# A selective-scan kernel with the engines' instruction lists in another order

**Profiler page.** How to read it: one execution, slowest core, us unless ns; L and a number is a source line. 1 busy time by engine, 2 the same in 40 slices (tenths; PEclk the granted TensorE clock), 3 DMA queues, 4 the chain that set the end, 5 groups by cost and what they waited for, 6 DMA issues and landing times. The chain is left out here.

```text
span 14539.7 us, 197681 instructions
## 1 busy us (share of the span) xinstructions
PE 12487.4 (86%) x51486; PEld 6366.1 (44%) x51486; DVE 12822.1 (88%) x7474; ACT 11112.3 (76%) x21526; POOL 12383.5 (85%) x4307
## 2 busy tenths in 40 slices
PE   7888888888888888888888888888888888888899
PEld 4444444444444444444444444444444444444767
DVE  3999999999999999999999999999999999998533
ACT  4888888888888888888888888888888888887211
POOL 2999999999999999999999999999999999997033
PEclk8999999999999999999999999999999999999799
DMA  4555554555455544555455554555555555554022
GB/s 104 152 156 153 156 151 149 154 150 156 150 157 157 153 150 149 155 149 157 150 161 152 153 150 149 155 150 156 152 159 152 153 150 149 154 152 143 24 64 56
DMA packets 827268, 2088.45 MB, mean 144 GB/s; under 512 B 101428, under 2 KB 382836, under 8 KB 827120
## 3 DMA queue, kind: packets, MB, share of 16 engines
q1 hardware_dynamic: 695216, 1686.51, 33.7%
q0 software_dynamic: 131280, 400.72, 14.7%
q10 hardware_dynamic: 720, 0.55, 0.0%
HBM read 1416.26 MB, written 286.41 MB: 117 GB/s over the span
## 5 line engine op out<-in xcount | busy, mean ns | idle before, releaser
L997 POOL TENSOR_TENSOR dbu<-dtu_rep,b_rep 128x1944 f32<-128x1944 f32 x2053 | 9183.0, 4478 | 861.0 <-DVE h L923 827.9
L923 DVE TENSOR_TENSOR_SCAN h<-ps,dbu 128x972 f32<-128x972 f32 x4103 | 8655.3, 2159 | 90.4 <-ACT ps L702 90.3
L702 ACT ACTIVATE ps<-dt_rep,A_cur 128x323 f32<-128x323 f32 x12312 | 5890.2, 520 | 1817.0 <-DVE h L923 1735.6
L528 PE MATMUL ps<-h,fold 128*32 128x486 f32 x16392 | 3888.8, 596 | 0.0
L931 DVE TENSOR_TENSOR h<-h,ps 128x1944 f32<-128x1944 f32 (+1 forms) x2050 | 3582.2, 1777 | 0.0
L598 PE MATMUL ps<-u_raw,w_cv 128*128 128x162 f32 (+7 forms) x8256 | 1830.0, 375 | 120.3 <-ACT u_raw L738 70.1
L1006 POOL TENSOR_TENSOR h<-h,c_rep 128x972 f32<-128x972 f32 x769 | 1916.9, 2493 | 0.0
L528 PEld LDWEIGHTS ps<-h,fold 128*32 128x32 f32 x16392 | 793.7, 111 | 2039.8 <-issue 2039.8
L598 PEld LDWEIGHTS ps<-u_raw,w_cv 128*128 128x128 f32 x8256 | 1340.1, 190 | 771.9 <-ACT u_pre L745 181.5
L571 PE MATMUL ps<-x_T,ident 96*96 x1024 | 399.9, 472 | 798.2 <-issue 429.9
L515 PE MATMUL ps<-c_rows,sel_c 16*128 16x324 f32 x2052 | 830.0, 484 | 230.2 <-DVE h L931 230.2
(11 more groups left out here) (184 smaller groups left out, 12316.3 us busy)
## 6 DMA issues: line engine op xcount, KB each, us to landing
dtu_rep<-dtu_rows SPq DMA_DIRECT2D x1028, 486.0 KB, 5.0
dt_rep<-dt_rows SPq DMA_DIRECT2D x1028, 486.0 KB, 6.1
b_rep<-b_rows SPq DMA_DIRECT2D x1028, 162.0 KB, 5.5
dt<-exp_x POOLq DMA_DIRECT2D x258, 486.0 KB, 4.5
dt<-dtu POOLq DMA_DIRECT2D x258, 486.0 KB, 4.4
dt<-u_pre POOLq DMA_DIRECT2D x257, 486.0 KB, 4.5
dt_rows<-dt SPq DMA_DIRECT2D x257, 486.0 KB, 2.7
dtu_rows<-dtu SPq DMA_DIRECT2D x257, 486.0 KB, 2.9
```

What stands on the lines that cost most here:

```text
L528: mm = pe.matmul(y_ps[32 * r:32 * r + 32, half, :], fold[:, :], flat(h, step)[:, half * YW:(half + 1) * YW], start=(s < NR), stop=(s == la ...
L702: ins = act.activation(decay[s % 2][:, it * L + 1:(it + 1) * L], dt_rep[:, s % NR, it, 1:L], ACT.Exp, scale=A_cur[:, it * N + s:it * N + s ...
L923: dve.tensor_tensor_scan(flat(h, s), decay[s % 2], flat(dbu, s), 0.0, ALU.mult, ALU.add).then_inc(s_scan, 1)
L997: pool.tensor_tensor(steps(dbu, s, 2), steps(dtu_rep, r, 2), each(b_rep[:, q, :], 2), ALU.mult).then_inc(s_dbu, 1)
```

**Starting point.**

| | before |
|---|---|
| median of three runs | 14520.77 us (14516.92 to 14521.1) |
| profiled execution, its own time | 14541.47 us |
| span of the profiled execution | 14539.7 us |
| VectorE (DVE) busy | 12822.1 us, 88% of the span |
| TensorE (PE) busy | 12487.4 us, 86% |
| GpSimd (POOL) busy | 12383.5 us, 85% |
| ScalarE (ACT) busy | 11112.3 us, 76% |
| mean granted TensorE clock | 0.975 of full speed |

**Computes.**

```python
def causal_conv(u, w, b):
    uc = jnp.swapaxes(u, 1, 2)
    y = lax.conv_general_dilated(uc, w, (1,), [(K - 1, 0)], ..., feature_group_count=I)
    return jnp.swapaxes(y + b[None, :, None], 1, 2)

def selective_scan(u, dt, A, Bm, Cm, Dp):
    def step(h, inp):
        u_t, dt_t, B_t, C_t = inp
        dA = jnp.exp(dt_t[:, :, None] * A)
        h = dA * h + (dt_t * u_t)[:, :, None] * B_t[:, None, :]
        y = jnp.einsum('bin,bn->bi', h, C_t)
        return (h, y)
    ...
    return jnp.moveaxis(ys, 0, 1) + u * Dp

def mamba_layer(x, p):
    in_w, cw, cb, xp_w, dtw, dtb, a_log, dp, ow, nw = p
    h = rmsnorm(x, nw)
    xz = jnp.einsum('blh,ch->blc', h, in_w)
    u, z = jnp.split(xz, 2, axis=-1)
    u = jax.nn.silu(causal_conv(u, cw, cb))
    proj = jnp.einsum('bli,ci->blc', u, xp_w)
    dt_r, Bm, Cm = (proj[..., :R], proj[..., R:R + N], proj[..., R + N:])
    dt = jax.nn.softplus(jnp.einsum('blr,ir->bli', dt_r, dtw) + dtb)
    A = -jnp.exp(a_log)
    y = selective_scan(u, dt, A, Bm, Cm, dp)
    y = y * jax.nn.silu(z)
    return x + jnp.einsum('bli,hi->blh', y, ow)
```

**Modification.** The same operations are put in another order on every engine: TensorE, ScalarE, VectorE, GpSimd and the queue that issues the DMAs (SyncE). The decays, scans and sums of a unit now run in the order 0 to 15. On TensorE the sums 12 and 14 stand together ahead of the second z projection; before, 14 stood ahead of it and 12 behind it. The gate still waits for the sum that is last in TensorE's list, which is now 14. TensorE's second u projection, broadcast 1 of C, ScalarE's copy of the first u half and decay 7, VectorE's scan 6 and product 2, and GpSimd's input product 8 and product 3 move over the unit's border from the end of one pass of the loop to the start of the next; GpSimd's last addition for dt (`ge_add` 2) moves the other way. The wait of TensorE ahead of the loop and one final count are adapted.

```diff
--- before.py
+++ after.py
@@ -332,12 +332,12 @@
 
 DEEP = 4
 
-EXPS = (1, 0, 3, 2, 5, 4, 6, 7, 8, 9, 10, 11, 13, 12, 15, 14)
-SCANS = (1, 0, 3, 2, 4, 5, 6, 7, 8, 9, 10, 11, 13, 12, 15, 14)
+EXPS = (0, 1, 2, 3, 4, 5, 6, 7, 8, 9, 10, 11, 12, 13, 14, 15)
+SCANS = (0, 1, 2, 3, 4, 5, 6, 7, 8, 9, 10, 11, 12, 13, 14, 15)
 INPUTS = (0, 2, 4, 6, 8, 10, 12, 14)
 PRODUCTS = (0, 2, 6, 4, 8, 10, 13, 14)
 POOL_PRODUCTS = (3, 7, 12)
-SUMS = (0, 2, 4, 6, 8, 10, 14, 12)
+SUMS = (0, 2, 4, 6, 8, 10, 12, 14)
 
 ALONE = (2, 3, 6, 7, 12, 13)
 SUMMED = 2
@@ -630,7 +630,7 @@
         def bank_before(u):
 
             if runs(u - 1, 3):
-                return s_ur, 2 * (u + 2) + 2
+                return s_ur, 2 * (u + 2) + 1
             if runs(u - 1, 4):
                 return s_lnss, u + 4
             return None
@@ -644,15 +644,18 @@
 
             v, q, on = pass_of(u, par)
             freed = bank_before(u)
+            if on[2]:
+                freed = te_u(pe, v[2], q[2], 1, freed)
+            if on[0]:
+                te_bcast(pe, v[0], q[0], 1)
+            if on[2]:
+                freed = te_conv(pe, v[2], 0, freed)
             if on[0]:
                 te_sum(pe, v[0], 2)
             if on[2]:
-                freed = te_conv(pe, v[2], 0, freed)
+                freed = te_conv(pe, v[2], 1, freed)
             if on[0]:
                 te_skip(pe, v[0], q[0])
-            if on[2]:
-                freed = te_conv(pe, v[2], 1, freed)
-            if on[0]:
                 te_bcast(pe, v[0], q[0], 2)
                 te_sum(pe, v[0], 4)
             if on[2]:
@@ -660,7 +663,6 @@
                 freed = te_dt(pe, v[2], 0, freed)
             if on[0]:
                 te_sum(pe, v[0], 6)
-                te_bcast(pe, v[0], q[0], 3)
             if on[2]:
                 freed = te_dt(pe, v[2], 1, freed)
             if on[0]:
@@ -668,27 +670,24 @@
             if on[4]:
                 freed = te_ss(pe, v[4], freed)
             if on[0]:
+                te_bcast(pe, v[0], q[0], 3)
                 te_sum(pe, v[0], 10)
             if on[2]:
                 freed = te_z(pe, v[2], q[2], 0, freed)
+            if on[0]:
+                te_sum(pe, v[0], 12)
+                te_sum(pe, v[0], 14)
+            if on[2]:
+                freed = te_z(pe, v[2], q[2], 1, freed)
             if on[1]:
                 te_bcast(pe, v[1], q[1], 0)
             if on[0]:
-                te_sum(pe, v[0], 14)
-            if on[2]:
-                freed = te_z(pe, v[2], q[2], 1, freed)
-            if on[0]:
-                te_sum(pe, v[0], 12)
                 freed = te_out(pe, v[0], 0, freed)
                 freed = te_out(pe, v[0], 1, freed)
-            if on[1]:
-                te_bcast(pe, v[1], q[1], 1)
             if on[3]:
                 freed = te_u(pe, v[3], q[3], 0, freed)
             if on[1]:
                 te_sum(pe, v[1], 0)
-            if on[3]:
-                freed = te_u(pe, v[3], q[3], 1, freed)
 
 
 
@@ -832,22 +831,25 @@
         def scalar_step(act, u, par):
 
             v, q, on = pass_of(u, par)
+            if on[2]:
+                se_ur(act, v[2], 0)
+            if on[0]:
+                se_decay(act, v[0], 7)
+            if on[2]:
+                se_ur(act, v[2], 1)
             if on[0]:
                 se_decay(act, v[0], 8)
-            if on[2]:
-                se_ur(act, v[2], 1)
+            if on[3]:
+                se_rstd(act, v[3])
+            if on[0]:
+                se_decay(act, v[0], 9)
+            if on[2]:
+                se_conv(act, v[2], 0)
+            if on[0]:
+                se_decay(act, v[0], 10)
+                se_decay(act, v[0], 11)
             if on[4]:
                 se_sq(act, v[4])
-            if on[0]:
-                se_decay(act, v[0], 9)
-            if on[3]:
-                se_weighted_x(act, v[3], q[3])
-            if on[0]:
-                se_decay(act, v[0], 10)
-            if on[2]:
-                se_conv(act, v[2], 0)
-            if on[0]:
-                se_decay(act, v[0], 11)
             act.preload_act_table_set(SILU_SET)
             if on[1]:
                 se_silu_z(act, v[1], q[1])
@@ -856,63 +858,60 @@
                 se_silu_u(act, v[2], q[2])
             act.preload_act_table_set(MAIN_SET)
             if on[0]:
+                se_decay(act, v[0], 12)
+            if on[2]:
+                se_xp(act, v[2])
+            if on[0]:
                 se_decay(act, v[0], 13)
             if on[2]:
-                se_xp(act, v[2])
-            if on[0]:
-                se_decay(act, v[0], 12)
-            if on[2]:
                 se_dt(act, v[2], 0)
             if on[0]:
+                se_decay(act, v[0], 14)
+            if on[2]:
+                se_dt(act, v[2], 1)
+            if on[0]:
                 se_decay(act, v[0], 15)
-            if on[4]:
-                se_copy_nw(act, v[4])
-            if on[0]:
-                se_decay(act, v[0], 14)
-            if on[2]:
-                se_dt(act, v[2], 1)
-            if on[1]:
-                se_copy_A(act, v[1])
             if on[2]:
                 se_exp_x(act, v[2])
             if on[4]:
                 se_log_ss(act, v[4])
             if on[1]:
-                se_decay(act, v[1], 1)
-            if on[3]:
-                se_copy_cb(act, v[3])
-            if on[2]:
+                se_copy_A(act, v[1])
+            if on[2]:
+                se_log(act, v[2])
                 se_one_plus(act, v[2])
             if on[1]:
                 se_decay(act, v[1], 0)
-            if on[2]:
-                se_log(act, v[2])
+                se_decay(act, v[1], 1)
+            if on[2]:
+                se_less(act, v[2])
                 se_z(act, v[2], 0)
+            if on[3]:
+                se_copy_cb(act, v[3])
+            if on[2]:
+                se_c_rows(act, v[2], q[2])
+            if on[1]:
+                se_decay(act, v[1], 2)
+            if on[2]:
+                se_z(act, v[2], 1)
             if on[1]:
                 se_decay(act, v[1], 3)
-                se_decay(act, v[1], 2)
-            if on[4]:
-                se_rstd(act, v[4])
-            if on[2]:
-                se_z(act, v[2], 1)
-                se_c_rows(act, v[2], q[2])
-                se_less(act, v[2])
-            if on[1]:
-                se_decay(act, v[1], 5)
             if on[0]:
                 se_out(act, v[0], 0)
             if on[1]:
                 se_decay(act, v[1], 4)
+            if on[4]:
+                se_copy_nw(act, v[4])
+            if on[1]:
+                se_decay(act, v[1], 5)
             if on[0]:
                 se_out(act, v[0], 1)
+            if on[4]:
+                se_weighted_x(act, v[4], q[4])
             if on[2]:
                 se_lost(act, v[2])
             if on[1]:
                 se_decay(act, v[1], 6)
-            if on[3]:
-                se_ur(act, v[3], 0)
-            if on[1]:
-                se_decay(act, v[1], 7)
 
 
 
@@ -954,34 +953,34 @@
 
             v, q, on = pass_of(u, par)
             if on[0]:
+                ve_product(dve, v[0], 2)
+                ve_scan(dve, v[0], 6)
                 ve_scan(dve, v[0], 7)
-                ve_product(dve, v[0], 6)
                 ve_scan(dve, v[0], 8)
                 ve_scan(dve, v[0], 9)
+                ve_product(dve, v[0], 6)
                 ve_product(dve, v[0], 4)
                 ve_scan(dve, v[0], 10)
                 ve_scan(dve, v[0], 11)
                 ve_product(dve, v[0], 8)
                 ve_product(dve, v[0], 10)
+                ve_scan(dve, v[0], 12)
                 ve_scan(dve, v[0], 13)
-                ve_scan(dve, v[0], 12)
+                ve_scan(dve, v[0], 14)
                 ve_scan(dve, v[0], 15)
-                ve_scan(dve, v[0], 14)
                 ve_product(dve, v[0], 13)
                 ve_product(dve, v[0], 14)
             if on[1]:
+                ve_scan(dve, v[1], 0)
                 ve_scan(dve, v[1], 1)
-                ve_scan(dve, v[1], 0)
             if on[0]:
                 ve_gate(dve, v[0], q[0])
             if on[1]:
+                ve_scan(dve, v[1], 2)
                 ve_scan(dve, v[1], 3)
-                ve_scan(dve, v[1], 2)
                 ve_product(dve, v[1], 0)
-                ve_product(dve, v[1], 2)
                 ve_scan(dve, v[1], 4)
                 ve_scan(dve, v[1], 5)
-                ve_scan(dve, v[1], 6)
 
 
 
@@ -1025,9 +1024,9 @@
         def gpsimd_step(pool, u, par):
 
             v, q, on = pass_of(u, par)
-            if on[1]:
-                ge_add(pool, v[1], 2)
-            if on[0]:
+            if on[0]:
+                ge_dbu(pool, v[0], 8)
+                ge_product(pool, v[0], 3)
                 ge_dbu(pool, v[0], 10)
             if on[1]:
                 ge_dtu(pool, v[1], q[1])
@@ -1035,23 +1034,22 @@
                 ge_dbu(pool, v[0], 12)
                 ge_product(pool, v[0], 7)
```

(100 more changed lines are left out.)

**Forecast.** VectorE sets the scan stage's pace: a 51.04 us unit loses the 3.0 us gate wait, regains 0.6 us idle and becomes 48.65 us. Over 256 units that is 610 us less: 13,910 us, range 13,760 to 14,250.

**Outcome.** Faster: a run takes 5.4% less time than it did.

| | before | after |
|---|---|---|
| median | 14520.94 us (4 runs) | 13737.46 us (4 runs, 13728.83 to 13739.52) |
| ratio to before | | 0.9459, interval 0.9443 to 0.9476 |
| VectorE busy | 12822.1 us, 88% | 12798.7 us, 93% |
| TensorE busy | 12487.4 us, 86% | 12220.8 us, 89% |
| GpSimd busy | 12383.5 us, 85% | 12370.2 us, 90% |

The change saved 783 us. The windows view of the kernel after, the same stretch as the earlier trace rows: length, busy time of TensorE, its weight loads, VectorE, ScalarE and GpSimd, granted clock, DMA share, GB/s.

A forecast was written before the change was run, and what follows sets the result against it.

The forecast's parts named there:

- The main cause: Scan stage: VectorE's gate waits for a fold sum behind the second z projection; sums together ahead of it free 3.0 us a unit.
- the new idle time: VectorE in the scan stage: GpSimd's small slack, the later z copy and tight decays give back 0.6 us a unit.
- VectorE's own work: Scan stage: VectorE is busy for 48.0 us of each 51.04 us unit, and the change removes no work.
- the wait at the gate that the change removed: VectorE's only idle time, ahead of the gate, released by TensorE's fold sums: 3.02 us a unit, predicted to go.
- Small slack: GpSimd is busy 47.2 us a unit, almost no slack in 48; its input products must stay ahead of the scans.
- The rival of the prediction: Later shared-bank chain from second z projection costs more than the gate gains; decay waits, about 14,780 us; chance of slower 0.11.

**Why the prediction had the right cause and too small a gain.**

**The main cause, which the prediction named, holds.** The kernel before lost 3.0 us a unit because VectorE's gate waited for a fold sum that stood on TensorE's list behind the second z projection, and that projection waited for ScalarE to empty the shared bank. With only this projection put behind both sums, and nothing else of the change, the kernel took 14011 us instead of 14526: the gate's wait went from 3.0 us a unit to 0. With only this projection put back between the sums in the changed kernel, it took 14396 us instead of 13737, and the wait was back at 2.7 us. In the changed kernel VectorE is busy for 1996.9 of 2000 us in the scan stage, a unit takes 47.98 us instead of 51.04, and 3.06 us x 256 units are 783 us.

**The step that failed was a term of the sum: the new idle time.** The prediction gave back 0.6 us a unit, 154 us in all, because GpSimd was busy for 47.2 us of a unit, because ScalarE now copies the first z half after two decays, and because its decays had only tenths of a microsecond to spare. Measured from 2000 to 12000 us, VectorE's new idle time is 18.4 us in 208 units, 0.09 us each: 6.6 us of it for GpSimd and 9.2 us for decays. With the projection moved alone it was 1.03 us a unit, so such a cost exists; it is the rest of the reorder that took it away. The groups of the kernel after:

```profile
L922 DVE TENSOR_TENSOR_SCAN h<-ps,dbu 128x972 f32<-128x972 f32 x3332 | 7029.5, 2159 | 18.4 <-ACT ps L701 9.2 <-POOL dbu L996 6.6
...
L573 PE MATMUL ps<-y_gated,w_o 128*96 128x324 f32 x2496 | 762.2, 441 | 0.0
L571 PE MATMUL ps<-x_T,ident 96*96 x832 | 330.6, 479 | 295.5 <-ACT x_T L731 169.3 <-issue 96.5 <-ACT z_pre L725 29.7
```

The half microsecond between 0.6 and 0.09 is 0.51 x 256 = 131 us of the 173 us by which the forecast of 13910 us was too high. Most of the rest is small change in the same sum. VectorE's own work came to 47.93 us a unit (9981.6 / 208.25), not 48.01: about 20 us. And the wait at the gate that the change removed was 3.06 us over the longer stretch (598.3 / 195.8), not 3.0: about 15 us. Its row in the kernel before, 2000 to 12000 us:

```profile
L940 DVE TENSOR_TENSOR y_gated<-ps,z_act 128x972 f32<-128x972 f32 x196 | 229.4, 1170 | 598.3 <-PE ps L528 598.3
```

The low end of the range, 13760 us, lay above what full use of VectorE gives by the rows of before, 14521 - 3.02 x 256 = 13748 us. The measured time is a little below even that, so the range had to reach somewhat past the bound.

**Small slack was no proof of a loss.** That GpSimd had almost none was right. With one extra product of 0.65 us a unit on GpSimd the changed kernel took 13856 us, 0.46 us a unit more. In its units whose output projection ran at the upper clock level the price was 0.27 us (48.22 instead of 47.95 us). With four such products it took 15007 us, 5.0 us a unit for 2.6 us of work: 2.3 us in units at the upper level, and the rest because every other unit ran its output projection at the lower level and took 55.58 instead of 50.27 us. But an engine with 47.2 us of work in a unit of 48 costs nothing as long as each result is there when it is wanted, and the new lists see to that.

**What the other moves are worth, and why they hid in the prediction.** The prediction asked what the rest of the reorder might cost, not what it might gain. Measured by the two pairs, it is worth 274 us with the projection behind the sums (14011 to 13737) and 130 us with it between them (14526 to 14396). With the projection moved alone, VectorE waits 209.8 us in 204 units for scans' inputs, 203.3 us of it for ScalarE's decays; that is 1.03 us a unit and, less the 0.09 that stays in the changed kernel, 240 of the 274 us.

These waits come with TensorE's lower clock level. In 51 of 203 units of that trace nearly all output matmuls ran at it, 3.45 us instead of 1.80 for a half. ScalarE waits for the projection and writes the decays late, VectorE waits 3.0 us, and the unit takes 51.15 us. In the 104 units with all output matmuls at the upper level VectorE waits 0.05 us and the unit takes 48.01 us, against 47.95 us for such units of the changed kernel. So at the upper level the old order of everything else costs 0.06 us a unit, some 15 us in all, and most of the 274 us is the price of the slow units. The changed kernel does not make a slow projection cheaper: in its two units at the lower level VectorE waited 3.0 and 4.0 us. It makes it rare, 8 of 207 units with any slow output matmuls instead of 99 of 203. In it the broadcast fills part of TensorE's wait ahead of the output projection and ScalarE copies the second z half at once; that wait is 0.6 us on average where it was 2.2, and an output matmul takes 441 ns, against 546.

With the projection between the sums no unit of either kernel was slow. There the other moves shorten the wait at the gate from 3.05 to 2.70 us a unit, about 90 of the 130 us; what makes up the rest is open.

**The rival of the prediction** was that a later second z projection would delay the output projection, the u projection and the convolution until VectorE waited for decays, at about 4 us a unit. The path is real: VectorE's 1.03 us with the projection moved alone come along it. But it takes the lower clock to open it, since at the upper level the same order costs VectorE 0.05 us. In the changed kernel the waits for decays are 9.2 us in 10000.

**What stays open.** The clock's part in the 274 us is shown; what sets the clock is not. With the copy of the second z half one operation earlier on ScalarE, beside the moved projection, TensorE's wait for it fell from 2.2 to 1.9 us, no unit ran nearly wholly at the lower level any more, and the kernel took 13799 us. With the broadcast put into that wait instead, the lower level stayed in 41 of 203 units and the kernel took 13914 us. The earlier copy also helps where slow matmuls remain: in units whose output matmuls average 600 to 700 ns VectorE waited 1.5 us instead of 2.0. No run separates which of the new orders keeps the clock up in the changed kernel, and none changes the clock alone.

**What to carry to other kernels.**

When an engine that sets the pace waits in one place only, look at what stands ahead of its releaser in the other engine's list: here one projection, waiting on a shared bank, was worth 515 to 659 us by its place alone. Price the best case by the busy time of the busiest engine and let the range reach a little past it, since here the lists were packed to within 0.1 us a unit of it. After such a gain the next engines have hardly any slack: the same kernel that hid a 3 us wait paid 5.0 us for 2.6 us of work added to the wrong list. Where a clock has two levels, sort the units of a trace by it before blaming an order: the mean of 1.03 us here was 0.05 us in half of the units and 3.0 us in a quarter of them.

**What the runs showed of the hardware.**

The granted clock of TensorE goes to and fro between its two levels, 2.4 and 1.2 GHz, in the kernel in which only the projection was moved, whose TensorE is 87% busy. Behind the same wait of 2.12 us the same six matmuls took 1.80 us in one unit and 3.45 us in another, so the wait by itself does not decide. TensorE's longest idle time in the scan stage was 1.75 us in the kernel before and 1.64 us in the changed one, and 0 of 195 and 8 of 207 units had slow output matmuls; with one wait of about 2.2 us in each unit 99 of 203 had them. What a slow unit costs is set by who waits for TensorE: VectorE waited 3.0 us in a unit whose output projection ran at the lower level. The Trainium skill, page TensorE: Matmul & The Clock Gate, section HAM oscillation — how this bites in real kernels, describes such a back and forth between the levels in a kernel whose TensorE waits for a DMA again and again. The traces here agree in kind (0.78 and 1.39 us for the same pair of matmuls), though TensorE waits for ScalarE here.

VectorE and GpSimd did not slow each other down. A scan took 2159 ns before and after. In the kernel before, 184 scans during which GpSimd was idle for most of the time took 2154 ns on average, and the 2547 during which it was busy throughout 2159 ns. GpSimd's recorded work is 47.2 us a unit in both kernels (9252.1 / 195.8 and 9832.5 / 208.25). The Trainium skill, page SBUF — State Buffer, section SBUF: two separate sides, says that the two engines share one pair of ports, which is held for a whole instruction either by GpSimd or by VectorE in a two-port mode or with two inputs in SBUF. VectorE's scans and products here take one of their inputs from PSUM, and the measured durations agree with that.
